# A graph network's first weight scaling moved from layer 0 to the end of the build

## The diff under test

Layer 0's bound and scaling are now made in the build. After the last one-hots the vector engine makes the bound's parts, the edge weights' pieces, and then the scale, the scaled weights and the inverse. TensorE makes the two products of the bound between tile 13 and tile 14 (of 0 to 24) of the last aggregation chunk, with a column of ones read 128 times instead of a matrix of ones. The four idle products of layer 0 are gone. The functions are the ones that the later layers use, moved outward and given their tiles as arguments; layers 1 to 4 issue the same instructions as before.

```diff
-WARM_START, WARM_TAIL, WARM_FLAG = 45, 4, 4
+WARM_START, WARM_TAIL = 45, 4
...
+BOUNDS_TILE = 14
...
+        def bound_parts(V, steps, uw, ab, ub):
+            w2 = wp[:, W2T:W2T + HID].rearrange("p (h f) -> p h f", h=2)
+            parts = uw.rearrange("p (h f) -> p h f", h=2)
+            steps.then(absolute(V, ab, wp[:, BNW:BNB + 2]))
+            steps.then(V.scalar_tensor_tensor(ub, ab[:, 0:2], float(N_NODES) ** 0.5, ab[:, 2:4], ALU.mult, ALU.add))
+            steps.then(absolute(V, parts, w2))
+            V.tensor_tensor(parts, parts, ub.unsqueeze(2).to_broadcast([P, 2, D]), ALU.mult).then_inc(uw_done, 1)
+
+        def bounds(pe, l, ones, uw, bank):
+
+            pe.wait_ge(uw_done, l + 1)
+            for h in range(2):
+                last = nc.tensor.matmul(bank[:, 0:D], ones, uw[:, h * P:(h + 1) * P], start=(h == 0), stop=(h == 1))
+            last.then_inc(bound, 1)
+
+        def scale_of_bound(V, dve, steps, row, bank, l):
+            steps.then(absolute(V, row[:, 0, :], wp[:, B2:B2 + D]))
+            dve.wait_ge(bound, l + 1)
+            steps.then(V.scalar_tensor_tensor(row[:, 1, :], row[:, 0, :], 1e-30, bank[:, 0:D], ALU.max, ALU.add))
+
+            steps.then(V.tensor_scalar(row[:, 2, :].bitcast(I32), row[:, 1, :].bitcast(I32), 0x7F800000, None, ALU.bitwise_and))
+            steps.then(V.reciprocal(row[:, 3, :], row[:, 2, :]))
+
+        def scale_weights(V, steps, row):
...
+            steps.then(V.tensor_scalar(row[:, 0, :], row[:, 3, :], TOP, None, ALU.mult))
+            steps.then(V.tensor_tensor(b2, b2, row[:, 0, :], ALU.mult))
+            steps.then(V.tensor_tensor(w2, w2, row[:, 0:1, :].to_broadcast([P, 2, D]), ALU.mult))
+
+        def scale_back(V, steps, row):
+
+            steps.then(V.tensor_scalar(row[:, 3, :], row[:, 2, :], 1.0 / TOP, None, ALU.mult))
+            steps.then(V.tensor_tensor(row[:, 1, :], row[:, 3, :], ident[:, :], ALU.mult))
+            V.tensor_reduce(inv[:, 0:1], row[:, 1, :], AX.X, ALU.add).then_inc(w2_scaled, 1)
...
                     V.tensor_scalar(w1, w1, 1.0 / LN_SCALE, None, ALU.mult).then_inc(w1_scaled, 1)
+                    dve.wait_ge(s_cnt, strip_at(STRIPS - 1) + 1)
+                    bound_parts(V, steps, uw0, ab0, ub0)
                     dve.wait_ge(m_ps, 1)
                     edge_weight_pieces(V, steps, mt0, stack_ps)
+                    scale_of_bound(V, dve, steps, row0, cnt_ps[0], 0)
+                    scale_weights(V, steps, row0)
+                    scale_back(V, steps, row0)
...
                     for k in range(NODE_TILES):
+                        if k == BOUNDS_TILE:
+                            bounds(pe, 0, ones[:, 0:1].to_broadcast([P, P]), uw0, cnt_ps[0])
                         if k == NODE_TILES - 1:
                             pe.wait_ge(s_copy, 16 * CHUNKS)
                         last = agg0_products(k, c, agg0_ps[c % 2], k == NODE_TILES - 1)
...
                     pe.wait_ge(ones_done, 1)
                     pe.sem_inc(rest_free, 1)
-                    keep_busy(WARM_FLAG)
                     for c in range(CHUNKS):
                         hidden(0, c, (0, 1) if c < LATE else (0,))
-                        if c == 1:
-                            bounds(0)
...
                     def layer(l, final):
-                        steps = weights(l, final)
-                        parts = {1: scale_of_bound, 2: scale_weights, 3: scale_back}
+                        if later(l):
+                            steps = weights(l, final)
                         for c in range(LATE):
                             for h in range(2):
                                 statistics(l, c, h)
-                            if c in parts and not final:
-                                parts[c](l, steps)
+                            if not later(l) or final:
+                                continue
+                            if c == 1:
+                                scale_of_bound(V, dve, steps, row, bound_ps, l)
+                            if c == 2:
+                                scale_weights(V, steps, row)
+                            if c == 3:
+                                scale_back(V, steps, row)
```

More of the change, by code:

```diff
@@ L225, in gin_program @@
         flag = sb(whole, "flag", [1, 1], I32)
+        inv = sb(whole, "inverse_scale", [P, 1], F32)
         def half_of(s):
@@ L248, in gin_program @@
         w1_scaled = sem("w1_scaled")
+        w_chain = sem("weights_chain")
+        uw_done = sem("bound_parts_done")
+        bound = sem("bound_summed")
+        w2_scaled = sem("w2_scaled")
         def edge_weight_product(pe, bank):
@@ L260, in edge_weight_pieces, with absolute @@
             V.tensor_copy(m6[:, :], mt[:, :]).then_inc(m_done, 1)
+        def absolute(V, out, v):
+            return V.scalar_tensor_tensor(out, v, -1.0, v, ALU.mult, ALU.max)
+        def bound_parts(V, steps, uw, ab, ub):
[17 more added lines that the diff above has]
+        def scale_weights(V, steps, row):
+            b2 = wp[:, B2:B2 + D]
+            w2 = wp[:, W2T:W2T + HID].rearrange("p (h f) -> p h f", h=2)
+            steps.then(V.tensor_scalar(row[:, 0, :], row[:, 3, :], TOP, None, ALU.mult))
[5 more added lines that the diff above has]
+            V.tensor_reduce(inv[:, 0:1], row[:, 1, :], AX.X, ALU.add).then_inc(w2_scaled, 1)
         with ExitStack() as ctx:
@@ L302, in gin_program @@
             key_lo = carve(KEYS * 2).rearrange("p (g t) -> p g t", t=2)
+            uw0, row0 = lo_oh[0][:, 0:2 * HID].bitcast(F32), lo_oh[0][:, 2 * HID:2 * HID + 8 * D].bitcast(F32).rearrange("p (n f) -> p n f", n=4)
+            ab0, ub0 = a_oh[0][:, 0:8].bitcast(F32), a_oh[0][:, 8:12].bitcast(F32)
             sums = agg0[0:REC, 0:CW]
@@ L1204, in gin_program @@
             ones = sb(ctx, "ones2", [P, P], F32)
-            inv = sb(ctx, "inverse_scale", [P, 1], F32)
             stats = sb(ctx, "bn_stats", [P, 2, CHUNKS * 6], F32)
@@ L1231, in gin_program @@
             ones_done = sem("ones_made")
[L1232 to L1235, removed]
             agg_done = sem("agg_done")
@@ L1263, in gin_program @@
             )
-            WSTEPS, M_STEPS = 16, 4
+            WSTEPS = 16
             def tiles_of(u):
@@ L1328, in _ @@
                 def _(pe):
-                    def keep_busy(n):
-                        for _ in range(n):
-                            nc.tensor.matmul(agg_ps[1][:, 0:LW], adj[:, 0, 0:P], adj[:, 0, 0:LW], start=True, stop=True)
                     def aggregate(l, c, b):
@@ L1390, in edge_weights @@
                         edge_weight_product(pe, edge_ps).then_inc(m_ps, 1)
[L1392 to L1398, removed]
                     def relus_wait(l, u, h):
@@ L1440, in layer @@
                         if not final:
-                            bounds(l)
+                            bounds(pe, l, ones[:, :], uw[:, :], bound_ps)
                         for c in range(3, CHUNKS):
@@ L1543, in _ @@
                     V = nc.vector
-                    def absolute(out, v):
-                        return V.scalar_tensor_tensor(out, v, -1.0, v, ALU.mult, ALU.max)
                     def weights(l, final):
-                        steps = Steps(dve, w_chain, l * WSTEPS)
+                        steps = Steps(dve, w_chain, (l - 1) * WSTEPS)
                         dve.wait_ge(l_wp, (l + 1) * 16)
                         w1 = wp[:, W1A:W1A + HID]
[L1553 to L1560, removed]
+                        V.tensor_scalar(w1, w1, inv[:, 0:1], None, ALU.mult).then_inc(w1_scaled, 1)
@@ L1561, in weights @@
+                        dve.wait_ge(m_ps, l + 1)
+                        edge_weight_pieces(V, steps, mt, edge_ps)
                         if final:
                             return steps
[L1565 to L1568, removed]
@@ L1569, in weights @@
-                        steps.then(absolute(parts, w2))
-                        V.tensor_tensor(parts, parts, ub.unsqueeze(2).to_broadcast([P, 2, D]), ALU.mult).then_inc(uw_done, 1)
-                        return steps
[L1574 to L1596, removed]
+                        bound_parts(V, steps, uw[:, :], ab, ub)
@@ L1659, in layer @@
                                 statistics(l, c, h)
-                            if c in parts and not final:
-                                parts[c](l, steps)
-                        assert final or steps.n == WSTEPS
+                            if not later(l) or final:
[6 more added lines that the diff above has]
+                                scale_back(V, steps, row)
+                                assert steps.n == WSTEPS
                         normalise(l)
```

## What the kernel has to compute

```python
h = concatenate([segment_sum(x[src], dst) + x, segment_sum(edge_emb, dst) + eb], axis=1)
h = h @ w1.T + b1
h = (h - mean(h, 0)) * rsqrt(var(h, 0) + 1e-5) * bn_w + bn_b
h = relu(h) @ w2.T + b2            # relu again behind all layers but the last
...
x = x + five_layers(relu(layernorm(x)))
```

## Baseline

| what | value |
|---|---|
| time, median of 3 runs | 640.02 us (639.36 to 640.08) |
| profiled execution, its own time | 638.48 us |
| its span | 636.7 us |
| TensorE busy (PE) | 596.7 us, 94% |
| VectorE busy (DVE) | 336.3 us, 53% |
| ScalarE busy (ACT) | 249.9 us, 39% |
| granted clock of TensorE, 216 to 258 us | 1.00 in each of eight stretches |
| DVE instructions on `bound_row` in layer 0 | 10, together 3.46 us |

### One profiled run, no edit

One profiled execution on the slowest core, in us unless ns is written; L12 is line 12 of the kernel. 1 busy time (PEld: TensorE's weight loads), 2 busy tenths in 40 slices (PEclk: granted clock), 3 DMA queues, 4 the chain that ended last, 5 costly groups with the idle time before them and its releaser, 6 DMA issues.

```text
span 636.7 us, 13078 instructions
## 1 busy us (share of the span) xinstructions
PE 596.7 (94%) x5569; PEld 369.4 (58%) x5569; DVE 336.3 (53%) x708; ACT 249.9 (39%) x544; POOL 53.3 (8%) x59
## 2 busy tenths in 40 slices
PE   6789899879999989999999999999999999999996
PEld 5677677746566644844446644448544458444456
DVE  6999999979899927721214521116411118101126
ACT  0389877646666624601214411116211117011123
POOL 5550224400000000000000000000000000000000
PEclk9899899998999999999999999999999999999999
DMA  5990000000000000000000100000100000100024
GB/s 149 325 296 5 3 4 28 7 7 2 5 5 2 5 4 2 15 19 1 1 1 2 33 1 1 2 1 1 34 1 1 1 2 2 34 1 1 1 72 131
DMA packets 13321, 19.23 MB, mean 30 GB/s; under 512 B 2263, under 2 KB 7397, under 8 KB 13251
## 3 DMA queue, kind: packets, MB, share of 16 engines
q1 hardware_dynamic: 12099, 16.00, 8.3%
q0 software_dynamic: 1152, 2.20, 1.3%
HBM read 16.26 MB, written 1.60 MB: 28 GB/s over the span
## 4 chain that ended last, share of the span: by engine, by line
PE 58%; DVE 3%; ACT 1%; issue 0%; POOLq 0%; DVEq 0%
PE bank L1345 41%; PE bank L1414 9%; PE bank L1381 6%; PE bank L1376 2%; DVE bn_stats L1600 1%; ACT h L1487 1%; DVE bn_small L1606 0%; PE bank L251 0%; ACT bn_small L1483 0%; PE bank L1396 0%; DVE h L1651 0%; PE bank L1332 0%; DVE bound_row L1583 0%; DVE bn_small L1611 0%; DVE bn_small L1613 0%
## 5 line engine op out<-in xcount | busy, mean ns | idle before, releaser
L1345 PE MATMUL bank<-adj,h_pieces 128*128 128x504 bf16 (+1 forms) x1372 | 263.5, 351 | 0.0
L1345 PEld LDWEIGHTS bank<-adj,h_pieces 128*128 128x128 f16 x1372 | 122.9, 97 | 141.4 <-issue 10.2
L1600 DVE BATCH_NORM_STATS2 bn_stats<-bank 128x6 f32<-128x504 f32 (+1 forms) x70 | 42.5, 626 | 216.4 <-PE bank L1381 215.7
L954 ACT ACTIVATE adj<-bank 128x450 bf16<-128x450 f32 x175 | 95.4, 549 | 61.3 <-PE bank L814 57.5
L1468 ACT ACTIVATE h<-bank 128x504 f32<-128x504 f32 (+1 forms) x28 | 15.2, 543 | 226.6 <-PE bank L1345 226.6
L441 DVE TENSOR_TENSOR h<-iota_lo,h 128x1536 bf16<-128x1536 bf16 (+2 forms) x95 | 86.0, 905 | 10.0 <-PE bank L814 7.4
L806 PE MATMUL bank<-h 128*128 128x75 bf16 x1064 | 68.6, 200 | 16.8 <-DVE h L441 16.3
L447 PE MATMUL bank<-adj,h_pieces 128*128 128x450 bf16 x343 | 83.3, 355 | 0.9 <-POOL adj L578 0.9
L806 PEld LDWEIGHTS bank<-h 128*128 128x128 bf16 x1064 | 55.2, 99 | 47.0 <-DVE h L441 25.3
L837 PE MATMUL bank<-h,adj 128*17 128x40 f32 (+11 forms) x1752 | 75.4, 202 | 7.4 <-DVE h L616 5.3
L837 PEld LDWEIGHTS bank<-h,adj 128*17 128x17 f32 x1752 | 65.5, 101 | 12.2 <-DVE h L616 9.9
(11 more groups left out here) (153 smaller groups left out, 365.1 us busy)
## 6 DMA issues: line engine op xcount, KB each, us to landing
adj<-attr SPq DMA_DIRECT2D x1, 2524.5 KB, 22.3
adj<-attr SPq DMA_DIRECT2D x1, 1963.5 KB, 14.6
weights<-wpack SPq DMA_DIRECT2D x5, 323.0 KB
out<-h SPq DMA_DIRECT2D x6, 256.0 KB
adj<-attr SPq DMA_DIRECT2D x1, 1402.5 KB, 6.1
adj<-attr SPq DMA_DIRECT2D x2, 561.0 KB, 5.1
h<-mpack SPq DMA_DIRECT2D x5, 179.0 KB, 2.3
adj<-order SPq DMA_DIRECT2D x2, 202.0 KB, 2.6
```

Of the source, the lines that this page charges most:

```text
L954: nc.scalar.activation(out_view(u), bank_view(n % CNT_BANKS), ACT.Copy).then_inc(s_ev, 1)
L1345: last = nc.tensor.matmul(agg_ps[b][:, 0:w], hp[:, k, s, :], adj[:, k, c * LW:c * LW + w], start=(k == 0 and s == 0), stop=stop and s == p ...
L1600: V.bn_stats(stats[:, h, ds(c * 6, 6)], w1_bank(c, h)).then_inc(st_done, 1)
```

## Measured

The kernel needs nearly the same time, 0.23% less.

The kernel after took 639.18 us (median of 22 runs, 637.6 to 641.13), the kernel before 640.16 us in the same sittings (median of 22). The medians differ by 0.98 us. The ratio is 0.9977 with a 95% interval of 0.9966 to 0.9988: about 1.5 us faster, between 0.8 and 2.2 us. One run of the kernel before took 654.51 us, in a slower state of the chip, and the ratio leaves it out. Timed again in another sitting, the kernel after took 640.03 us and the kernel before 641.38 us, a ratio of 0.9976 (0.9958 to 0.9994).

What follows compares the result with a forecast made beforehand. TensorE was taken to set the build's end, and layer 0's statistics to wait behind weight work on the vector engine. Terms: -0.84 - 1.6 + 0.55 = -1.9 us, giving 638.2 us, range 637.3 to 639.3.

Steps and rivals of the forecast that it cites:

- The idle products of layer 0 stand on the path: Start of layer 0: without its four idle products, the first useful product comes 0.84 us earlier (239.05 - 238.21).
- issue after the branch might eat a part of the term: Block boundary before layer 0: a smaller loss, called likelier than the clock's fall, taking part of the 0.84 us.
- The scaling on the vector engine paces layer 0: Layer 0, first hidden product to first half's last statistics: 11.5 us without bound and scaling, against 13.1 us; gain 1.6 us.
- The bound's products cost 0.45 to 0.60 us in the aggregation: Last aggregation chunk of the build: the bound's products now lie on TensorE's path, summed as a 0.55 us cost.
- The scaling is hidden behind the rest of the aggregation chunk: End of the build: 21 of 49 products, 4.1 us, follow the bound, against about 3.5 us of vector work.
- The way to a slower end, a fall of the clock without the idle products: After the branch gap: hidden products partly at half speed, 5 us lost, about 643.1 us; given little, slower overall 0.06.
- The reason given for little belief: Against the clock's fall: the clock stayed at 1.00 through idle stretches of 1.5 us further on in layer 0.

## Afterwards

### Why the prediction was right, and where its terms were off

The main cause of the outcome: in layer 0 the vector engine had to make ten instructions of weight scaling between the statistics, behind which the evacuations free the banks, and this work, not TensorE, paced the layer. Moved to the end of the build, where that engine had nothing to do, it gives 1.30 us; the four idle products give 0.71 us; the move costs 0.63 us at the end of the build. Together that is 1.38 us, read between two instructions around the change in the two profiles, where the times say 1.5 us (0.8 to 2.2). The forecast had 1.9 us, from a gain of 0.84 us for the idle products, a gain of 1.6 us for the scaling and a cost of 0.55 us.

Each term has the right sign and cause, and both gains were put too high. The measured 639.18 us lies in the forecast range of 637.3 to 639.3 us, but close to its upper end. That it lies there is in part luck, as the level of the times moves between sittings: in a later one the same kernel took 640.03 us, outside the range, with the kernel before at 641.38 us.

- *The idle products of layer 0 stand on the path.* Right. The term was put at 0.84 us and is 0.71 us in the change, 0.72 us when they alone were taken from the kernel before, and 0.68 us when they alone were put back. The rest is a first useful product that starts about 0.13 us later after the gap at the block boundary than the first idle one did (TensorE idles 1.44 instead of 1.30 us). The prediction had allowed that issue after the branch might eat a part of the term. A part was eaten, and the trace names issue there once TensorE's wait for the matrix of ones is out of the way; why it takes longer ahead of the useful product is not shown.
- *The scaling on the vector engine paces layer 0.* Right. With this work alone put back, the time from the layer's first hidden product to the last statistics of the first half went from 11.79 to 13.08 us, although the bound's products stayed away. The term was put at 1.6 us and is 1.30 us. The first four chunks take 8.48 us, as reckoned (8.5 us). The way from there over chunk 4, its statistics and its evacuation to the statistics of chunk 6 was put at some 3.0 us, without its parts, and takes 253.79 - 250.48 = 3.31 us: 1.33 us to the first statistics, 0.72 us to the evacuation, 0.74 us to chunk 6's products and 0.52 us to their statistics.
- *The bound's products cost 0.45 to 0.60 us in the aggregation.* Right, 0.45 us. (The row read for it counts four records, which are two products and not four.) In layer 0 they had cost nothing, since the vector engine was behind them: with the scaling put back there and these products left in the build, the layer took 13.08 us, as with both (13.09 us). So this part of the move was no gain: it took products from a place where they were hidden to one where they are not.
- *The scaling is hidden behind the rest of the aggregation chunk.* Right. The inverse is ready at 239.43 us (239.14 + 0.29), ahead of the end of the chunk's evacuation on the scalar engine at 240.40. With the bound's products put at the end of the chunk, the layer began 2.69 us later.
- *Not foreseen:* the last chunk began 0.18 us later, as GpSimd's two additions in front of it took 0.81 instead of 0.63 us. The vector engine now makes the bound's parts at the same time. With these parts made a little earlier, and in another tile, the additions took 0.63 us again.
- *The way to a slower end, a fall of the clock without the idle products.* It did not happen, and the granted clock was 1.00 from the end of the build to the layer's first projection. The mechanism is real, but it hangs on four other idle products, those at the end of the build in front of the gap, which the change keeps. Without those the kernel after lost 1.66 us and the kernel before 1.77 us. The reason given for little belief, idle stretches of 1.5 us further on in the layer at a clock of 1.00, does not hold: the only such stretch in the trace of before is idle time of the weight loads (1.54 us), while the products' own gap there was 0.73 us.

```profile
251.62 0.10 PEld L1376 LDWEIGHTS bank<-edge_sums,edge_weights 102*128 102x128 bf16 x1 [1.54 <-ACT h L1473]
251.62 0.22 PE L1376 MATMUL bank<-edge_sums,edge_weights 102*128 102x101 bf16 x1 [0.73 <-ACT h L1473]
```

The runs give a better reason: at this block boundary TensorE idled for 1.28 to 1.48 us in ten profiles, and the clock stayed at 1.00 behind it; in the other three it idled for 2.15, 2.19 and 4.12 us, and the clock fell.

What stays open is the build ahead of the change, which took 225.1 to 230.2 us in 13 profiles. The granted clock lapses there, to between 0.79 and 0.89 from 16 to 32 us and to between 0.89 and 1.00 from 128 to 160 us, but the lapses do not order the profiles strictly, and why they differ from run to run was not tried. In the profiles almost all of the spread that the change does not explain lies there, so it is the likely reason why the time's interval is 1.4 us wide after 22 runs.

### What to carry to other kernels

Work moved off an engine pays where that engine releases what the others wait for; price the move by the engine that paces the old place and the one that paces the new, as products that were hidden in the one may stand in the open in the other (0.45 us here, won back when they were made in a gap of TensorE). Where the run's front varies by several us, cut the trace at two instructions around the change: pieces cut so repeated within 0.06 us, while whole spans went the wrong way. Before idle products are taken out, see which of them lie in front of a gap and which behind it.

### What the runs showed of the hardware

The clock can fall after TensorE has started again. In the kernel after without the four idle products at the end of the build, TensorE idled for 2.19 us up to 239.97 us, and its first two hidden products still took 0.58 us. The granted clock was 1.00 until 241 us and 0.50, the lower of its two levels (1.2 and 2.4 GHz), from 241.5 to 244 us, where the next pair took 1.04 us; from 245 us it was 1.00 again. It can also fall before: with the bound's products at the end of the chunk, TensorE idled for 4.12 us up to 242.92 us, the granted clock was 0.50 from 241.5 to 248 us, and the first pair took 1.00 us. A gap of 1.44 us at the same place, with four idle products in front of it, had no such end. The Trainium skill, "TensorE: Matmul & The Clock Gate", Part 1, says that "the default state is throttled, and activity releases the throttle"; the trace agrees, with a granted clock of 0.91, 0.67 and 1.00 in three stretches of 4 us from 238 us on in the first of these kernels. Each kernel in which the clock fell here ran once, so how often it falls is not known.

The vector engine and GpSimd slowed each other. Two additions of GpSimd took 0.81 us beside the vector engine's absolute values and products of two SBUF operands, 0.63 us without; the vector product of 128x256 took 0.49 us beside them and 0.42 us elsewhere. The Trainium skill, "SBUF — State Buffer", section "SBUF: two separate sides", says that vector operations with two SBUF inputs and GpSimd take one shared pair of ports in turn. The numbers fit that; no run here changed the operands to prove it, and the run without the slowing made the parts in another tile as well as earlier.

The end of a block did not wait for TensorE's idle products: from the last useful product of the build to the first of layer 0 it took 2.19 us with them and 2.19 us without.
